# Scaling K alone by both inverse deviations, with every score matmul in fp32

## Chip, cores and metric

The kernel runs on all 8 cores of one Trainium2 chip. Each core computes one image of the batch, and the cores exchange nothing. The metric is the device time in microseconds of the slowest core; the kernel before takes 445.48 us (median of 3 runs, 445.08 to 446.26).

## What is computed

For each image x of 256 channels by 128 x 128 pixels (16384 pixels, "tokens"):

```python
u   = groupnorm(x, 32 groups)                        # per image
q   = (u + pos) @ Wq.T + bq                           # pos: sine position table
k   = LN_head((u + pos) @ Wk.T + bk) * gK + bK        # LN over the 32 channels of a head
v   = LN_head(u @ Wv.T + bv) * gV + bV                # 8 heads of 32 channels
S_h = k_h.T @ v_h / 16384                             # 32 x 32 a head, sum over all pixels
o   = LN_channels(2 * q @ S) * g_ln + b_ln
y   = x + o
```

The normalisation of K and V over a head means that each pixel and head has two standard deviations, one for K and one for V. A rotation of each head's 32 channels into 31 is folded into the weights, so K and V are computed with 31 columns a head, already without their mean; the 32nd column of each head in the buffers is free, and in the kernel before it holds 1.0, which carries the gains' and biases' terms through the same matmul.

## The kernel before

The image stays in SBUF (`x_image`, 2 halves of 128 channels by 32 groups of 512 pixels). A group is 4 rows of pixels, and a pair is half a group (256 pixels as 2 tiles of 128), so there are 32 groups and 64 pairs. The work has three stages.

**Stage 1** (to about 86 us): the image is loaded, DVE gathers statistics (L401), a few tables are turned and scaled, and the first groups are normalised and split into an f16 high part and an f16 low part, in place.

**Stage 2** (about 86 to 315 us), for each pair p, in this order:
- PE projects K and V: 12 f16 matmuls of 496 columns (L1043 to L1045), into one of three PSUM buffers. It waits for the evacuation of pair p-3.
- DVE evacuates (L483) into one of four buffers `kv`, adding a table. It waits for the projection of p and for the scores of p-4, which read the same buffer.
- ACT squares (L754), DVE sums the squares of each head (L512), ACT takes the root (L779), DVE the reciprocal (L517): 32 values a pixel (2 tiles, K and V, 8 heads).
- Then the pair is scaled. Even pairs, the first odd one and the last three pairs: POOL multiplies K and V in place, 992 elements a partition (L949). Pairs 3, 5 and so on up to 59 ("split" pairs, 29 of them, `is_split`; the count holds for pairs with p // 2 from 1 to 29): POOL scales V and K one after the other (L937), ACT rounds each to f16 (L728, L733), and POOL (L956, V) and DVE (L499, K) subtract to get the low f16 halves. Of the last three pairs DVE scales V (L525) and POOL K.
- PE multiplies: 4 fp32 matmuls (8 instructions in the trace, L1075) of 128 x 128 columns, or for split pairs 8 f16 matmuls (L1066) which take the high and low halves of two heads at once.

Each engine has its order written out by hand. PE issues the projection of p and then the scores of p-4. DVE's order in group g, with p = 2g, is: evacuate p; reciprocal of p-2; low half of K of p-3 (L499); sum of p-1; in three groups of four, while there are late groups left, the low half of a later group of the image (L473, `late_low`); reciprocal of p-1; evacuate p+1; sum of p. ACT's and POOL's orders are in `phase1_group` and in the loop at the end of POOL's program; POOL also makes the low halves of the second channels (L927, `low_second`), and the order of the last group is written out apart (`g == GROUPS - 1`).

**The passage** (about 303 to 320 us): the last pairs in small steps (L492, L765, L505); the f16 score sums are copied out of PSUM (`copy_split`, L773) and folded into the others by 16 small matmuls (`fold_split`, L1086); the sums are masked and multiplied with Wq's table. `keep_clock` issues matmuls whose result nobody reads.

**Stage 3** (from about 320 us to the end): for each group PE projects out with 24 f16 matmuls (L1104 to L1106), DVE adds and takes statistics, ACT normalises (L827), PE turns the result back (L1122), ACT applies gain and bias (L837), POOL adds the reloaded image (L965), and SP stores.

## Time and profile before

| | |
|---|---|
| median of 3 runs | 445.48 us |
| profiled execution, span of the slowest core (core 6) | 443.4 us |
| spans of the eight cores | 437.8 to 443.4 us |
| busy: PE, DVE, ACT, POOL | 353.5, 374.6, 322.6, 303.1 us |
| DMA moved | 68.58 MB |

The rows of a timeline give the start in us, the duration in us, the engine, the line, the operation, what it writes and reads, how many instructions, and in brackets how long the engine had been idle and what ended that. Two instructions of one engine overlap a little, so what an instruction costs its engine is the distance to the start of the next one, not its duration. PE's instructions are pipelined, so for PE only distances between starts are used.

### The profile page before, as it was taken

To read this page: it belongs to the slowest core of one execution; us is meant where nothing else is said; L and a number is where in the kernel's file an instruction comes from. 1 tells how busy PE (TensorE), PEld (TensorE's weight loads), DVE (VectorE), ACT (ScalarE), POOL (GpSimd) and SP (SyncE) were. 2 spreads that over 40 slices of the span, in tenths; PEclk is the share of its full clock that TensorE was granted. 3 is DMA by queue.
4 is the path that set the end of the run, shared out by engine and by line. 5 is a ranking of instruction groups with operands and counts; after the bars stand their busy time and mean duration, and the time that the engine had idled before them with its cause. 6 is when DMAs were issued, how large, how long until landed. Compare 5 with 4: busy or idle time off the path is not lost.

```text
span 443.4 us, 6998 instructions; the slowest of 8 cores (437.8 to 443.4 us)
## 1 busy us (share of the span) xinstructions
PE 353.5 (80%) x2420; PEld 241.9 (55%) x2420; DVE 374.6 (84%) x740; ACT 322.6 (73%) x639; POOL 303.1 (68%) x240
## 2 busy tenths in 40 slices
PE   3400233998898998989999989899799999999982
PEld 3400111454454554545454545455689999999971
DVE  0802999689999999999999999999488888888885
ACT  1001589398898888898889888674249999999993
POOL 2302436468998989999989899997206776666665
PEclk9855558799999999999999999999999999999997
DMA  7999970032221212121212222233256999999955
GB/s 216 303 317 321 334 256 1 1 92 68 71 79 60 92 48 91 48 92 49 91 47 94 63 77 73 66 88 99 95 143 217 302 292 302 306 300 314 292 196 189
DMA packets 39443, 68.58 MB, mean 155 GB/s; under 512 B 2128, under 2 KB 18512, under 8 KB 39408
## 3 DMA queue, kind: packets, MB, share of 16 engines
q1 hardware_dynamic: 39360, 68.01, 48.4%
q8 instruction: 19, 0.31, 0.3%
q14 instruction: 16, 0.13, 0.1%
q0 software_dynamic: 48, 0.13, 0.1%
HBM read 51.23 MB, written 16.90 MB: 154 GB/s over the span
## 4 chain that ended last, share of the span: by engine, by line
DVE 45%; ACT 24%; issue 15%; PE 11%; DMA 2%; POOL 1%; SPq 0%; DVEq 0%; ACTq 0%; POOLq 0%
DVE kv L483 13%; ACT sq L827 9%; ACT kv L837 9%; DVE ssum L512 9%; DVE kv L499 8%; DVE stats L401 4%; DVE rstd L517 3%; ACT u L700 3%; DMA x_image<-x_dram 2%; DVE x_image L473 2%; PE ps L1075 2%; PE ps L1045 2%; PE ps L1043 2%; PE ps L1044 2%; ACT ostd L824 2%
## 5 line engine op out<-in xcount | busy, mean ns | idle before, releaser
L1043 PE MATMUL ps<-wkv_hi,x_image 128*128 128x496 f16 x256 | 96.2, 376 | 6.2 <-POOL x_image L923 6.2
L1045 PE MATMUL ps<-wkv_hi,x_image 128*128 128x496 f16 x256 | 96.1, 375 | 0.0
L1044 PE MATMUL ps<-wkv_lo,x_image 128*128 128x496 f16 x256 | 96.1, 375 | 0.0
L965 POOL TENSOR_TENSOR x_image<-x_image,kv 128x1024 f32<-128x1024 f32 (+1 forms) x27 | 62.9, 2330 | 27.9 <-ACT kv L837 21.2
L949 POOL TENSOR_TENSOR kv<-kv,rstd 128x992 f32<-128x992 f32 (+1 forms) x35 | 76.3, 2181 | 6.7 <-DVE rstd L517 6.7
L483 DVE TENSOR_TENSOR kv<-ps,kvtab 128x992 f32<-128x992 f32 x63 | 72.6, 1153 | 3.7 <-PE ps L1075 2.2
L512 DVE TENSOR_REDUCE ssum<-sq 128x32 f32<-128x992 f32 x63 | 73.8, 1172 | 0.0
L937 POOL TENSOR_TENSOR sq<-kv,rstd 128x496 f32<-128x496 f32 x58 | 58.0, 1022 | 19.6 <-DVE rstd L517 19.6
L1104 PE MATMUL ps<-m_hi,x_image 128*128 128x256 f16 x256 | 69.8, 273 | 0.2 <-DVE m_lo L573 0.2
L1106 PE MATMUL ps<-m_hi,x_image 128*128 128x256 f16 x256 | 69.8, 273 | 0.0
L1105 PE MATMUL ps<-m_lo,x_image 128*128 128x256 f16 x256 | 69.8, 273 | 0.0
L754 ACT ACTIVATE sq<-kv 128x992 f32<-128x992 f32 x63 | 61.2, 1014 | 2.0 <-DVE kv L483 2.0
L827 ACT ACTIVATE sq<-sq,orstd 128x256 f32<-128x256 f32 x126 | 53.8, 497 | 7.8 <-DVE orstd L602 7.8
L700 ACT ACTIVATE u<-x_image,rowshift,grstd 128x128 f32<-128x128 f32 x116 | 48.3, 482 | 0.9 <-DVE rowshift L430 0.9
L401 DVE BATCH_NORM_STATS2 stats<-x_image 128x6 f32<-128x512 f32 x64 | 39.0, 677 | 11.3 <-DMA x_image<-x_dram 11.3
L594 DVE BATCH_NORM_STATS2 obn<-sq 128x6 f32<-128x256 f32 x128 | 44.6, 411 | 0.0
L837 ACT ACTIVATE kv<-ps,cst 128x512 f32<-128x512 f32 x62 | 44.2, 761 | 0.0
L589 DVE TENSOR_TENSOR sq<-ps,otab 128x512 f32<-128x512 f32 x64 | 41.3, 681 | 1.9 <-PE ps L1106 1.9
L1045 PEld LDWEIGHTS ps<-wkv_hi,x_image 128*128 128x128 f16 x256 | 25.2, 98 | 29.0 <-issue 1.0
L1043 PEld LDWEIGHTS ps<-wkv_hi,x_image 128*128 128x128 f16 x256 | 25.3, 99 | 28.6 <-issue 7.1
L1075 PEld LDWEIGHTS ps<-kv 128*128 128x128 f32 x280 | 36.4, 191 | 7.2 <-POOL kv L949 2.5
L1075 PE MATMUL ps<-kv 128*128 128x128 f32 x280 | 37.3, 276 | 2.2 <-POOL kv L949 1.6
(135 smaller groups left out, 626.4 us busy)
## 6 DMA issues: line engine op xcount, KB each, us to landing
x_image<-x_dram SPq DMA_DIRECT2D x60, 512.0 KB, 10.8
kvtab<-vrow_dram SPq DMA_DIRECT2D x32, 496.0 KB, 4.1
y_dram<-x_image SPq DMA_DIRECT2D x27, 512.0 KB, 4.9
kvtab<-x_dram SPq DMA_DIRECT2D x4, 512.0 KB, 4.2
y_dram<-kvtab SPq DMA_DIRECT2D x4, 512.0 KB, 4.8
kv<-wkv_dram SPq DMA_DIRECT2D x1, 512.0 KB, 5.7
y_dram<-x_image SPq DMA_DIRECT2D x2, 256.0 KB, 2.1
cst<-kept_dram SPq DMA_DIRECT2D x1, 489.5 KB, 7.5
```

Source lines behind the costliest of these rows:

```text
L483: dve.tensor_tensor(kept_places(kv[q][:]), heads(kv_ps[p % KVPS]), heads(kvtab[g % 2][:, 2 * h:2 * h + 2, 0:KV]), ALU.add).then_inc(kv_eva ...
L512: dve.tensor_reduce(ssum[:, p % KVR, :], squares(p)[:].rearrange("p (h d) -> p h d", d=DK)[:, :, 0:NR], AX.X, ALU.add).then_inc(summed, 1)
L827: ins = act.activation(z[i][:, t, :], z[i][:, t, :], ACT.Copy, scale=orstd[:, i, t:t + 1])
L837: ins = act.activation(wout[i][:, c, :], t_ps[i][:, c, :], ACT.Identity, bias=cols[:, 4, c:c + 1], scale=cols[:, 3, c:c + 1])
L949: pool.tensor_tensor(places, places, r.unsqueeze(len(places.shape) - 1).broadcast_to(list(places.shape)), ALU.mult).then_inc(scaled, 1)
L1043: pe.matmul(out, hi(c, g)[:, px], wkv_hi[:, c, :], start=c == 0, stop=False)
L1044: pe.matmul(out, hi(c, g)[:, px], wkv_lo[:, c, :], start=False, stop=False)
L1045: return pe.matmul(out, lo(c, g)[:, px], wkv_hi[:, c, :], start=False, stop=c == CH - 1)
L1075: mm = pe.matmul(s_ps[j], kv[q][:, t, C + j * P:C + (j + 1) * P], kv[q][:, t, j * P:(j + 1) * P], start=False, stop=False, skip_group_chec ...
L1104: pe.matmul(out, hi(c, g)[:, px], m_hi[:, c, :], start=c == 0, stop=False)
L1105: pe.matmul(out, hi(c, g)[:, px], m_lo[:, c, :], start=False, stop=False)
L1106: mm = pe.matmul(out, lo(c, g)[:, px], m_hi[:, c, :], start=False, stop=c == CH - 1)
```

## The change

The root of K's and of V's variance goes into the free 32nd column of each head of `kv` in place of the 1.0. DVE multiplies the two (2 tiles x 8 heads = 16 products a pixel), and takes the reciprocal of those 16. K, with its 32nd column, is multiplied by it: 512 elements a partition, contiguous in each head. V stays as it is. The product of the two columns and sums comes out as before: K' V = K V / (sK sV), the column of K becomes 1/sV, which with V gives V/sV, and so on. There are no ones to write, no f16 halves, no second set of score sums in PSUM and nothing to fold; the `fold` table leaves the constants. POOL scales pairs 0 to 60, DVE the last three. Everything else keeps its place.

```diff
@@ -82,7 +80,7 @@
 
 
 SETUP, NSETUP = _columns([("lrot", P), ("lone", P), ("wq", CH * C)])
-KEPT, NKEPT = _columns([("wqt", C), ("pos", P), ("cols", 9 * CH), ("unit", P + 1), ("blk8", P), ("mask", P), ("fold", 3 * TWO)])
+KEPT, NKEPT = _columns([("wqt", C), ("pos", P), ("cols", 9 * CH), ("unit", P + 1), ("blk8", P), ("mask", P)])
 
 
 def build(nc, x, wkv_in, kept_in, setup_in, vrow_dram, y):
...
 
             return sq[0] if p % 2 == 0 else sq[1 + p // 2 % 2]
 
-        def is_split(p):
-            return p % 2 == 1 and 1 <= p // 2 <= SPLITS
-
-        def split_number(p):
-
-            return p // 2
-
-        def split_parts(p, a):
-
-            blocks = slice(4 * a, 4 * a + 4)
-            src = squares(p)[:].rearrange("p (t b d) -> p t b d", t=2, d=TWO)[:, :, blocks, :]
-            out = kv[p % KVR][:].bitcast(F16).rearrange("p t (b s d) -> p t b s d", s=2, d=TWO)[:, :, blocks]
-            return src, out[:, :, :, 0, :], out[:, :, :, 1, :]
+        def std_places(p):
+
+            return kv[p % KVR][:].rearrange("p t (a h d) -> p t a h d", a=2, d=DK)[:, :, :, :, NR]
+
+        def both_scales(p):
+
+            return rstd[:, p % KVR, 0:2 * HEADS].rearrange("p (t h) -> p t h", t=2)
+
+        def both_stds(p):
+
+            return std[:, p % KVR, 0:2 * HEADS].rearrange("p (t h) -> p t h", t=2)
+
+        def k_heads(p):
+
+            return kv[p % KVR][:, :, 0:C].rearrange("p t (h d) -> p t h d", d=DK)
 
         def late_tiles(g):
 
...
@@ -514,39 +499,37 @@
 
             def inverse_std(p):
                 dve.wait_ge(std_ready, p + 1)
-                dve.reciprocal(rstd[:, p % KVR, :], std[:, p % KVR, :]).then_inc(rstd_ready, 1)
-
-            def scale_v(p):
-
-                q = p % KVR
+                place = std_places(p)
+                dve.tensor_tensor(both_stds(p), place[:, :, 0, :], place[:, :, 1, :], ALU.mult).then_inc(std_product, 1)
+                dve.wait_ge(std_product, p + 1)
+                dve.reciprocal(both_scales(p), both_stds(p)).then_inc(rstd_ready, 1)
+
+            def scale_last_k(p):
+
                 dve.wait_ge(rstd_ready, p + 1)
-                v = kept_places(kv[q][:, :, C:2 * C])
-                r = rstd[:, q, :].rearrange("p (t a h) -> p t a h", t=2, a=2)
-                dve.tensor_tensor(v, v, r[:, :, 1, :].unsqueeze(3).broadcast_to([P, 2, HEADS, NR]), ALU.mult
-                                  ).then_inc(last_v_scaled, 1)
+                k = k_heads(p)
+                dve.tensor_tensor(k, k, both_scales(p).unsqueeze(3).broadcast_to([P, 2, HEADS, DK]), ALU.mult
+                                  ).then_inc(last_scaled, 1)
 
             def phase1_group(g):
                 p = 2 * g
                 if g == GROUPS - 1:
                     evacuate(p)
                     inverse_std(p - 2)
-                    low_k(p - 3)
                     sum_squares(p - 1)
                     inverse_std(p - 1)
-                    scale_v(p - 1)
+                    scale_last_k(p - 1)
                     sum_squares(p)
                     evacuate_tiles(p + 1)
                     inverse_std(p)
                     sum_tiles(p + 1)
-                    scale_v(p)
+                    scale_last_k(p)
                     inverse_std(p + 1)
-                    scale_v(p + 1)
+                    scale_last_k(p + 1)
                     return
                 evacuate(p)
                 if g > 0:
                     inverse_std(p - 2)
-                if g > 2:
-                    low_k(p - 3)
                 if g > 0:
                     sum_squares(p - 1)
                     if late_group(g - 1) is not None:
...
                                ).then_inc(u1_ready, 1)
 
-            def high_v(p):
-
-                act.wait_ge(split_v_scaled, split_number(p))
-                src, high, _ = split_parts(p, 1)
-                act.copy(high, src).then_inc(v_hi, 1)
-
-            def high_k(p):
-                act.wait_ge(scaled, p + 1)
-                src, high, _ = split_parts(p, 0)
-                act.copy(high, src).then_inc(k_hi, 1)
-
...
@@ -747,10 +718,6 @@
                 if p % 2 == 0 and p >= 2:
 
                     act.wait_ge(summed, p - 1)
-                if p % 2 == 1 and p >= 7:
-
-                    act.wait_ge(k_lo, split_number(p - 4))
-                    act.wait_ge(v_lo, split_number(p - 4))
                 act.activation(squares(p)[:].rearrange("p (h d) -> p h d", d=DK)[:, :, 0:NR],
                                kv[p % KVR][:].rearrange("p t (h d) -> p (t h) d", d=DK)[:, :, 0:NR],
                                ACT.Square).then_inc(squared, 1)
@@ -758,25 +725,14 @@
             def square_tiles(p):
                 for t, ready, n, done in ((0, tile_evac, 1, tile_squared), (1, kv_evac, p + 1, squared)):
                     act.wait_ge(ready, n)
-                    if t == 0:
-
-                        act.wait_ge(k_lo, split_number(p - 4))
-                        act.wait_ge(v_lo, split_number(p - 4))
                     act.activation(squares(p)[:, 2 * C * t:2 * C * (t + 1)].rearrange("p (h d) -> p h d", d=DK)[:, :, 0:NR],
                                    kv[p % KVR][:, t, :].rearrange("p (h d) -> p h d", d=DK)[:, :, 0:NR],
                                    ACT.Square).then_inc(done, 1)
 
-            def copy_split():
-
-                act.wait_ge(split_done, 1)
-                for j in range(CH):
-                    ins = act.copy(s_split[:, j, :], split_ps[j])
-                ins.then_inc(split_copied, 1)
-
             def kv_std(p):
-                q = p % KVR
                 act.wait_ge(summed, p + 1)
-                act.activation(std[:, q, :], ssum[:, q, :], ACT.Sqrt, bias=eps[:, 1:2], scale=1.0 / DK).then_inc(std_ready, 1)
+                out, total = std_places(p), ssum[:, p % KVR, :].rearrange("p (t a h) -> p t a h", t=2, a=2)
+                act.activation(out, total, ACT.Sqrt, bias=eps[:, 1:2], scale=1.0 / DK).then_inc(std_ready, 1)
 
             def phase1_group(g):
                 p = 2 * g
...
 
-            pool.wait_ge(ql_ready, 1)
-            for t in kv:
-                pool.memset(t[:].rearrange("p t (h d) -> p t h d", d=DK)[:, :, :, NR:DK], 1.0)
-            for t in sq[1:3]:
-                ins = pool.memset(t[:].rearrange("p (h d) -> p h d", d=DK)[:, :, NR:DK], 1.0)
-            ins.then_inc(setup_done, 1)
...
 
             def scale_pair(p):
-                q = p % KVR
                 pool.wait_ge(rstd_ready, p + 1)
-                if is_split(p):
-
-                    r = rstd[:, q, :].rearrange("p (t a h) -> p t a h", t=2, a=2)
-                    for a, done in ((1, split_v_scaled), (0, scaled)):
-                        at = slice(a * C, (a + 1) * C)
-                        pool.tensor_tensor(kept_places(squares(p)[:].rearrange("p (t c) -> p t c", t=2)[:, :, at]),
-                                           kept_places(kv[q][:, :, at]),
-                                           r[:, :, a, :].unsqueeze(3).broadcast_to([P, 2, HEADS, NR]), ALU.mult).then_inc(done, 1)
-                    return
-                if p % 2 == 1:
-
-                    pool.memset(kv[q][:].rearrange("p t (h d) -> p t h d", d=DK)[:, :, :, NR:DK], 1.0)
-                r = rstd[:, q, :]
-                places = kv[q][:].rearrange("p t (h d) -> p (t h) d", d=DK)[:, :, 0:NR]
-                if p >= PAIRS - 3:
-
-                    places, r = (kept_places(kv[q][:, :, 0:C]), r.rearrange("p (t a h) -> p t a h", t=2, a=2)[:, :, 0, :])
-                pool.tensor_tensor(places, places, r.unsqueeze(len(places.shape) - 1).broadcast_to(list(places.shape)),
-                                   ALU.mult).then_inc(scaled, 1)
-
-            def low_v(p):
-
-                pool.wait_ge(v_hi, split_number(p))
-                src, high, low = split_parts(p, 1)
-                pool.tensor_tensor(low, src, high, ALU.subtract).then_inc(v_lo, 1)
+                k = k_heads(p)
+                pool.tensor_tensor(k, k, both_scales(p).unsqueeze(3).broadcast_to([P, 2, HEADS, DK]), ALU.mult
+                                   ).then_inc(scaled, 1)
 
             def residual(g):
                 pool.wait_ge(w_ready, g + 1)
...
@@ -978,13 +900,10 @@
             for g in range(GROUPS):
                 if g > 0:
                     scale_pair(2 * g - 2)
-                    scale_pair(2 * g - 1)
-                    if is_split(2 * g - 1):
-                        low_v(2 * g - 1)
+                    if g < GROUPS - 1:
+                        scale_pair(2 * g - 1)
                 if 1 <= g < GROUPS - 2:
                     low_second(g + 2)
-            scale_pair(PAIRS - 2)
-            scale_pair(PAIRS - 1)
             for g in range(GROUPS - 1):
                 residual(g)
                 if g == GROUPS - 4:
...
@@ -1057,35 +976,15 @@
 
             def scores(p):
                 q = p % KVR
-                if is_split(p):
-                    pe.wait_ge(k_lo, split_number(p))
-                    pe.wait_ge(v_lo, split_number(p))
-                    parts_kv = kv[q][:].bitcast(F16).rearrange("p t (a m d) -> p t a m d", a=2, d=2 * TWO)
-                    for t in range(2):
-                        for m in range(HEADS // 2):
-                            mm = pe.matmul(split_ps[m // 2][:, m % 2 * P:(m % 2 + 1) * P], parts_kv[:, t, 1, m, :],
-                                           parts_kv[:, t, 0, m, :], start=False, stop=False, skip_group_check=True)
-                    mm.then_inc(scored, 1)
-                    return
-                pe.wait_ge(scaled, p + 1)
-                if p >= PAIRS - 3:
-                    pe.wait_ge(last_v_scaled, p - (PAIRS - 4))
+                if p < PAIRS - 3:
+                    pe.wait_ge(scaled, p + 1)
+                else:
+                    pe.wait_ge(last_scaled, p - (PAIRS - 4))
                 for t in range(2):
                     for j in range(CH):
                         mm = pe.matmul(s_ps[j], kv[q][:, t, C + j * P:C + (j + 1) * P], kv[q][:, t, j * P:(j + 1) * P],
                                        start=False, stop=False, skip_group_check=True)
                 mm.then_inc(scored, 1)
-
-            def fold_split():
-
-                pe.wait_ge(split_copied, 1)
-                fold = param("fold")
-                for m in range(HEADS // 2):
-                    j, i = m // 2, m % 2
-                    for part in range(2):
-                        pe.matmul(s_ps[j][:, i * TWO:(i + 1) * TWO], fold[:, (1 - i) * TWO:(3 - i) * TWO],
-                                  s_split[:, j, (2 * i + part) * TWO:(2 * i + part + 1) * TWO],
-                                  start=False, stop=False, skip_group_check=True)
 
             def project_out(g):
                 i = g % 2
...
@@ -1152,13 +1050,7 @@
                 if p >= 4:
                     scores(p - 4)
             for p in range(PAIRS - 4, PAIRS):
-                if p == PAIRS - 2:
-                    fold_split()
                 scores(p)
-                if p == PAIRS - 3:
-
-                    pe.matmul(split_ps[1][:, 0:P], zero16[:], zero16[:], start=False, stop=False, skip_group_check=True
-                              ).then_inc(split_done, 1)
                 if p == PAIRS - 4:
 
                     pe.wait_ge(kv_evac, PAIRS - 2)
```

## Rows read from the trace of the kernel before

**Rows 1.** Stretches: busy us of each engine with counts, then PEclk, DMA share, GB/s

```profile
200.00:220.00 20.00, 18.79 (x112) 10.40 (x109) 19.37 (x23) 17.42 (x34) 18.02 (x15) 1.00 0.24 74
400.00:410.00 10.00, 10.00 (x94) 9.24 (x92) 8.78 (x36) 9.27 (x21) 6.62 (x4) 1.00 0.96 311
```

**Rows 2.** Waits from 120 to 300 us: waiter, releaser, total us, times, longest

```profile
PE ps L1066 <- DVE kv L499: 16.9, 26, 0.9
DVE kv L483 <- PE ps L1075: 1.9, 8, 0.2
```

**Rows 3.** Timeline, DVE: group 3's start, one group with late_low, next start

```profile
102.29 1.17 DVE L483 TENSOR_TENSOR kv<-ps,kvtab 128x992 f32<-128x992 f32 x1
...
196.33 1.17 DVE L483 TENSOR_TENSOR kv<-ps,kvtab 128x992 f32<-128x992 f32 x1
...
197.43 0.34 DVE L517 RECIPROCAL rstd<-std 128x32 f32<-128x32 f32 x1
...
197.69 1.45 DVE L499 TENSOR_TENSOR kv<-sq,kv 128x512 f16<-128x512 f32 x1
...
199.06 1.17 DVE L512 TENSOR_REDUCE ssum<-sq 128x32 f32<-128x992 f32 x1
...
200.15 1.25 DVE L473 TENSOR_TENSOR x_image<-u,x_image 128x512 f16<-128x512 f32 x1
...
201.32 0.34 DVE L517 RECIPROCAL rstd<-std 128x32 f32<-128x32 f32 x1
...
203.72 1.17 DVE L483 TENSOR_TENSOR kv<-ps,kvtab 128x992 f32<-128x992 f32 x1
```

**Rows 4.** Timeline, PE: first projection matmuls of pairs 5 and 6; one f16 score

```profile
93.92 0.37 PE L1043 MATMUL ps<-wkv_hi,x_image 128*128 128x496 f16 x1
...
97.31 0.37 PE L1043 MATMUL ps<-wkv_hi,x_image 128*128 128x496 f16 x1
...
199.19 0.62 PE L1066 MATMUL ps<-kv 128*128 128x128 f16 x8 [0.86 <-DVE kv L499]
...
199.65 0.37 PE L1043 MATMUL ps<-wkv_hi,x_image 128*128 128x496 f16 x1
```

**Rows 5.** Timeline: small DVE instructions, one beside a POOL instruction; a short reciprocal

```profile
79.19 0.16 DVE L416 TENSOR_TENSOR gsq<-gdev 128x1 f32<-128x1 f32 x1
79.21 1.16 POOL L923 TENSOR_TENSOR x_image<-u,x_image 128x512 f16<-128x512 f32 x1
79.38 1.00 DVE L418 TENSOR_TENSOR gvar<-gsq,mv 128x1 f32<-128x1 f32 x1
...
430.27 0.18 DVE L602 RECIPROCAL orstd<-ostd 128x4 f32<-128x4 f32 x1 [0.37 <-ACT ostd L824]
```

**Rows 6.** Timeline of the passage: steps between last full evacuation and last scores

```profile
303.40 1.19 DVE L483 TENSOR_TENSOR kv<-ps,kvtab 128x992 f32<-128x992 f32 x1 [0.25 <-PE ps L1075]
...
304.77 0.63 DVE L499 TENSOR_TENSOR kv<-sq,kv 128x512 f16<-128x512 f32 x1
...
305.62 0.61 PE L1066 MATMUL ps<-kv 128*128 128x128 f16 x8
...
311.32 1.25 DVE L505 TENSOR_REDUCE ssum<-sq 128x16 f32<-128x496 f32 x2 [0.86 <-ACT sq L765]
...
313.45 0.68 DVE L525 TENSOR_TENSOR kv<-kv,rstd 128x496 f32<-128x496 f32 x1
...
313.55 1.45 POOL L949 TENSOR_TENSOR kv<-kv,rstd 128x496 f32<-128x496 f32 x1
...
315.06 1.16 PE L1075 MATMUL ps<-kv 128*128 128x128 f32 x8 [0.63 <-POOL kv L949]
```

**Rows 7.** Timeline and stretch at the end: PE after its longest late gap

```profile
437.07 1.07 PE L1122 MATMUL ps<-cst,sq 128*128 128x128 f32 x8 [2.89 <-issue]
...
437.00:438.00 1.00, 0.93 (x8) 0.86 (x8) 0.00 (x0) 0.00 (x0) 1.00 (x1) 1.00 0.26 100
```

**Rows 8.** The page, DMA issues: KB each, us from issue to landing

```profile
cst<-kept_dram SPq DMA_DIRECT2D x1, 489.5 KB, 7.5
```

More of the change, by code:

```diff
@@ L67 @@
 U1R = 3
-SPLITS = (PAIRS - 6) // 2
-TWO = 2 * DK
 KVPS = 3
@@ L162, in build @@
         z = [s[:].rearrange("p (t c) -> p t c", t=GTILES) for s in sq[0:2]]
-        s_split = u0[0][:].rearrange("p (j c) -> p j c", j=CH)
         wout = [flat(t)[:, 0:CH * GPIX].rearrange("p (c t) -> p c t", c=CH) for t in kv[0:2]]
@@ L185, in build @@
         s_ps = [ps[:, 4 + j, 0:P] for j in range(CH)]
-        split_ps = [ps[:, 4 + j, P:P + 4 * TWO] for j in range(CH)]
         sv_ps = ps[:, 3, 0:CH * (P + 1)].rearrange("p (j d) -> p j d", j=CH)
@@ L263, in build @@
         lmat_ready = sem("lmat_ready")
-        setup_done = sem("setup_done")
         stats_done = sem("stats_done")
@@ L288, in build @@
         scaled = sem("scaled")
-        split_v_scaled = sem("split_v_scaled")
-        k_hi = sem("k_hi")
-        v_hi = sem("v_hi")
-        k_lo = sem("k_lo")
-        v_lo = sem("v_lo")
-        split_done = sem("split_done")
-        split_copied = sem("split_copied")
-        last_v_scaled = sem("last_v_scaled")
+        last_scaled = sem("last_scaled")
+        std_product = sem("std_product")
         scored = sem("scored")
@@ L493, in evacuate_tiles @@
                                       heads(kvtab[g % 2][:, 2 * h + t:2 * h + t + 1, 0:KV]), ALU.add).then_inc(done, 1)
-            def low_k(p):
-                dve.wait_ge(k_hi, split_number(p))
-                src, high, low = split_parts(p, 0)
-                dve.tensor_tensor(low, src, high, ALU.subtract).then_inc(k_lo, 1)
             def sum_tiles(p):
@@ L648, in _ @@
             normalise(2)
-            dve.wait_ge(setup_done, 1)
             dve.wait_ge(kadd_filled, 1)
@@ L786, in phase1_group @@
                     kv_std(p)
-                    copy_split()
                     square_tiles(p + 1)
@@ L803, in phase1_group @@
                     normalise(n, [t])
-                if g > 1:
-                    high_v(p - 1)
                 if late is not None:
                     high_first(late)
-                if g > 1:
-                    high_k(p - 1)
                 if g > 0:
@@ L1127, in _ @@
             group_norm_sums(0)
-            pe.wait_ge(setup_done, 1)
             for p in range(KVPS):
@@ L1212, in _tables @@
         "mask": np.kron(eye(P // DK), np.ones((DK, DK), f)),
-        "fold": np.tile(np.concatenate([np.zeros((TWO, TWO), f), eye(TWO), np.zeros((TWO, TWO), f)], axis=1), (2, 1)),
         "blk8": np.kron(eye(P // 8), np.full((8, 8), 0.125, f)),
```

## Prediction, made before the changed kernel was run

> **What bounds the kernel now.** I read the table of stretches first, because shares over the whole span mix three stages. In stage 2 DVE is busy 19.4 of 20 us, PE 18.8, POOL 18.0, ACT 17.4, with the clock at 1.00; in stage 3 PE is busy all the time [rows 1]. The change touches stage 2 and the passage behind it, so the next view is that of the waits in stage 2. PE waits for L499, DVE's half of the f16 split, 26 times and 16.9 us; DVE waits for PE only 8 times, 0.24 us each, in the groups that have no `late_low` [rows 2]. So DVE sets the pace, and PE stands close behind it. The timeline gives the pace: from group 3's evacuation at 102.29 to the last full one at 303.40 are 28 groups in 201.1 us, 7.18 us a group; one with `late_low` takes 203.72 - 196.33 = 7.39 us, and in it DVE has no gap [rows 3, 6]. The expected gain is therefore what DVE loses, but only down to the pace of the next engine.
>
> **DVE.** L499 costs the distance from its start to the next one, 199.06 - 197.69 = 1.37 us a group, and goes. Each of the two reciprocals costs 197.69 - 197.43 = 0.26 us now. Instead there is a product of 16 elements, a wait for it, and a reciprocal of 16. A dependent small instruction follows the one before by 79.38 - 79.19 = 0.19 us [rows 5]; with 16 elements and the strided reads I take 0.21. The reciprocal takes 0.34 us for 32 elements and 0.18 for 4, so 0.0057 an element and about 0.25 for 16: 0.09 less, and its step 0.17. The new pair of steps costs 0.21 + 0.17 + 0.02 = 0.40 us, 0.14 more than now. Bounds: a product below 0.19 isn't in the trace, so the step can't become cheaper than 0.10 more; at the top stands 1.00 us for a single-element product beside a POOL instruction [rows 5], that is 0.95 more. I take 0.14, because the product stands ahead of the scaling that it releases, so POOL is between instructions then (the rival below prices the opposite). A group with `late_low` becomes 7.39 - 1.37 + 2 x 0.14 = 6.30 us on DVE, one without it about 1.2 less [rows 3].
>
> **POOL and ACT.** POOL loses two scalings, a subtraction and half of the third scaling; what is left is two scalings of 512 elements and `low_second`, some 3.3 us of a 7 us group (a scaling of 496 took 1.45 us beside DVE's, the worst row, [rows 6]). ACT loses two roundings and was not last. Its roots are written with a stride; no row shows that alone. Between nothing and another 0.3 us each, ACT stays below DVE, so I take nothing. The wait of the squares for the f16 halves goes; what is late next there is nothing but the evacuation.
>
> **PE.** It exchanges 8 f16 matmuls for 4 fp32 ones in 29 pairs. The f16 scores cost 199.65 - 199.19 = 0.46 us; their eight instructions together last 0.62 us and the eight of an fp32 pair 1.16 [rows 4, 6], so fp32 costs about 0.5 more. A whole pair with fp32 scores, projection and all, costs 97.31 - 93.92 = 3.39 us at full clock with nothing waited for [rows 4]; so a group goes from about 6.3 to 2 x 3.39 = 6.78 us of pure PE work. This is more than DVE's 6.30. **PE becomes the bound**, at 6.78 us a group, and of DVE's saving of 1.09 us only some 0.4 count. Do PE's releases come in time? Count from the start of an even pair's evacuation, p = 2g, with the offsets of [rows 3]: the reciprocal of p-2 is ready at about 1.5 and POOL has scaled it before 3; PE wants it behind one pair and a projection more, at about 5.9. The reciprocal of p-1 is ready at about 4.2 and scaled by 5.5; PE wants it at about 9.3. The projection of p+3 wants the evacuation of p, done at 1.2, at 6.8. All have over 2.5 us of slack, so PE should run without a gap.
>
> **The Trainium skill against this step.** The granted clock is 1.00 in stage 2 with all eight cores at it [rows 1]. The Trainium skill, page "TensorE: Matmul & The Clock Gate", Part 1, warns that dense matmuls on three or more cores of a die can bring in a limiter that lowers the clock; here PE goes from 94% busy to about all. By the row it doesn't happen, and the price if it did is a rival below.
>
> **The sum.** The first projection of pair 5 starts at 93.92 and nothing that the change touches lies ahead of it on PE. Pairs 5 to 63, with the scores of 1 to 59, are 59 x 3.39 = 200.0 us, so the scores of 59 end at 293.9; before, they ended at about 306.2 [rows 4, 6]. The last full evacuation (pair 62) starts when the scores of 58 are done, at 293.9 - 3.39 = 290.5 instead of 303.40: **12.9 us**. In the passage, from there to the scores of pair 63 are now 315.06 - 303.40 = 11.66 us. L499 (0.6) goes; the 0.86 that DVE waited for the squares of the last pair goes, because ACT copied the f16 sums ahead of them; and POOL's scaling of 1.45 beside DVE's is replaced by DVE's alone, which ended at 313.45 + 0.68 = 314.13, 0.93 earlier [rows 6]. Four products are added, 4 x 0.14 = 0.56. The passage becomes 11.66 - 0.6 - 0.86 - 0.93 + 0.56 = 9.8 us: **1.8 us**. The 16 folding matmuls lay in PE's idle time and count nothing. The constants are 979 columns, 192 go, so a fifth of 489.5 KB: 96 KB at the head of a load, at the 311 GB/s that stage 3 shows [rows 1], **0.3 us**, bounded by 0 (if POOL's reduction there sets the end) and 1.5 (a fifth of its 7.5 us, [rows 8]). The ones that POOL wrote at 51 us lay in its idle time. Stage 3 begins from the last scores and its reloads from the last evacuations, which both move by about the same, so it shifts as it is.
>
> Total 15.0 us: 443.4 - 15.0 = 428.4 for the profiled span. The median lies 2.1 us above the span: **430.5 us**, 3.4% faster. Own range of this case 428 to 433: the fp32 pair at 3.39 or 3.40 (0.6 us), the passage within 1 us, the load.
>
> **Rivals.**
> - *Part of the gain stays with DVE.* DVE's two-input instructions on SBUF and POOL's shut each other out: the one-element product took 1.00 us instead of 0.16, from 79.38 to the end of POOL's at 80.37 [rows 5], and L499 took 1.45 beside POOL and 0.63 without [rows 3, 6]. (The Trainium skill, "GPSIMD Engine Reference", section 1 Specifications, says the SBUF interface is shared with VectorE instructions that have two SBUF inputs; the trace agrees.) For it: both products and `late_low` are such instructions, and PE is only 0.48 us a group above DVE. Against: POOL works half as long, and `late_low` has its wait already in the 6.30. If products wait in some groups, these take 7.0 instead of 6.78: up to 28 x 0.22 = 6 us, with the passage up to 9: 433 to 440.
> - *The other side: every product waits for POOL.* Then each costs 1.00 - 0.16 = 0.84 more, a group with `late_low` 6.30 + 1.68 = 7.98, the mean over three such and one without it about 7.7. That is 28 x (7.7 - 7.18) = 14.6 us more than now, less 2.1 of passage and load: 458 us. It turns the sign from about 0.6 us a product. Against it: POOL's only instruction that could still be running at the first product is `low_second`, which ends before the next group begins.
> - *PE's clock in stage 2.* Below a granted clock of 6.78 / 7.25 = 0.94 the whole gain is gone; nothing in the trace of this state shows it.
> - *PE's clock in the passage.* Without the folding PE has a gap of some 2.5 us before the scores of pair 62. A gap of 2.89 us at the end left the clock at 1.00 [rows 7]. (The same page of the Trainium skill, Part 1, says that the gate throttles an idle array; by that the gap could cost.) At half speed for 3 to 6 us PE loses 3 to 6 us: 433 to 437.
> - *Only stage 2 moves*, because stage 3 has DMA at 0.96 [rows 1] and waits for its reloads: they are issued by the same evacuations, so at most 2 us: 432.5.
>
> **Chances.** Forecast 0.66; part left with DVE 0.14; the clock in the passage 0.08; only stage 2 0.04; every product behind POOL 0.04; the clock in stage 2 0.02; something else 0.02. The range 427 to 438 holds the first, the clock in the passage, the small one and most of the second. A difference of 0.3%, 1.3 us, is about what this measurement can tell. Faster by more 0.92, the same 0.03, slower 0.05.
>
> **What would show it.** In the changed profile: stage 2 with PE at 20 of 20 us and DVE at some 17.5; evacuations of even pairs 6.78 us apart whatever `late_low` does; DVE's idle time before L483 released by PE's scores in every group; products of about 0.2 us, and none of 1 us; POOL about half busy; the last full evacuation at 290.5; 9.8 us from there to the last scores. Wrong if DVE shows no idle time, if PE waits for `kv`, or if PE's clock is below 1.00 between 90 and 320 us.

## The result, and the profile after

The changed kernel takes 434.86 us (median of 4 runs) against 445.80 of the kernel before: 0.975 times, 95% interval 0.9724 to 0.9775. One of its runs, 450.8 us, fell in the chip's slower state; here and below such runs count in the medians but not in the ratios. Timed again on another occasion (`e7`, below) it took 432.23 against 446.68, 0.968 (0.9653 to 0.9711). The forecast was 430.5, range 427 to 438: faster, by 3.4%, and measured are 2.5 to 3.2%. The narrower range of 428 to 433 holds only the second of the two medians.

The profiled execution of the changed kernel has a span of 433.6 us on its slowest core, again core 6. The page's shares of the span, the chain by engine, and the stretches of core 6 in stage 2 and in the passage (us busy of each engine, then the granted clock, DMA share and GB/s):

```profile
PE 362.2 (84%) x2403; PEld 259.4 (60%) x2403; DVE 334.5 (77%) x775; ACT 292.3 (67%) x579; POOL 200.9 (46%) x170
...
PE 52%; ACT 24%; DVE 10%; issue 10%; DMA 2%; POOL 1%; SPq 0%; ACTq 0%; DVEq 0%; POOLq 0%
...
200.00:240.00 40.00, 40.00 (x237) 25.18 (x237) 32.64 (x53) 31.02 (x59) 18.59 (x18) 1.00 0.25 77
...
300.00:302.00 2.00, 0.53 (x2) 0.53 (x3) 1.93 (x6) 0.35 (x1) 0.00 (x0) 0.71 0.76 182
302.00:304.00 2.00, 2.00 (x12) 2.00 (x11) 0.52 (x1) 0.00 (x0) 0.00 (x0) 0.50 0.90 342
304.00:306.00 2.00, 2.00 (x10) 1.35 (x9) 0.49 (x2) 0.00 (x0) 0.00 (x0) 0.50 0.03 8
```

PE is now busy all of stage 2 and carries half the chain; DVE, which was busy 97% of such a stretch [rows 1], has 18% to spare, POOL over half. The last three stretches are the surprise: in the passage the granted clock falls from 1.00 to 0.50 (0.71 is the mean of the stretch in which it falls), that is from 2.4 to 1.2 GHz.

DVE's waits for PE from 120 to 290 us (total, times, longest), and DVE's timeline in one group:

```profile
DVE kv L474 <- PE ps L985: 23.8, 25, 1.0
```

```profile
129.60 1.19 DVE L474 TENSOR_TENSOR kv<-ps,kvtab 128x992 f32<-128x992 f32 x1 [0.94 <-PE ps L985]
130.71 0.17 DVE L503 TENSOR_TENSOR std<-kv 128x16 f32<-128x16 f32 x1
130.92 0.25 DVE L505 RECIPROCAL rstd<-std 128x16 f32<-128x16 f32 x1
131.09 1.13 DVE L497 TENSOR_REDUCE ssum<-sq 128x32 f32<-128x992 f32 x1
132.13 0.71 DVE L464 TENSOR_TENSOR x_image<-u,x_image 128x512 f16<-128x512 f32 x1
132.83 0.19 DVE L503 TENSOR_TENSOR std<-kv 128x16 f32<-128x16 f32 x1
...
136.40 1.19 DVE L474 TENSOR_TENSOR kv<-ps,kvtab 128x992 f32<-128x992 f32 x1 [0.95 <-PE ps L985]
```

DVE waits for PE's scores in every group, 0.95 us, where it waited in 8 groups for 0.24 [rows 2]. The group takes 136.40 - 129.60 = 6.80 us. Product and reciprocal step on by 0.21 and 0.17 us, as forecast. `late_low` takes 0.71 instead of 1.25 us [rows 3].

The stages of all eight cores, from starts in their timelines: the variance of the second half (L416 before, L407 after), first and last full evacuation, masked sums, first projection out, end. From here on "the passage" is the way from the last full evacuation to the masked sums, and "the mixing" the way from there to the first projection out.

```
mean of 8 cores, us           before   changed  changed again
variance done at               76.70    77.73    75.70
to first evacuation             6.32     6.77     6.47
first to last evacuation      217.56   205.71   205.71
to the masked sums             12.96    11.75    11.53
to the first projection out     3.77     3.89     3.83
to the end                    123.41   123.69   123.51
from the variance to the end  364.02   351.81   351.05
```

From first to last evacuation the cores of the changed kernel agree to 0.02 us. When a core's variance is done spreads over 73 to 81 us in all kernels, and in 8 of the 12 profiles the slowest core is the one that is last there; so from here on kernels are compared by stage. The passage is 11.05 us on four cores of the changed kernel and 12.2 to 12.7 on cores 2, 3, 6 and 7.

### The profile page after: what moved, and what is told of

Read it like the earlier page. It is cut to its first block, busy times and chain, and to the rows that moved or that the text cites. A ratio compares the mean times of both kernels' runs of the same rounds, so it can differ in the third digit from the quotient of the medians.

```text
span 433.6 us, 6806 instructions; the slowest of 8 cores (424.5 to 433.6 us)
## 1 busy us (share of the span) xinstructions
PE 362.2 (84%) x2403; PEld 259.4 (60%) x2403; DVE 334.5 (77%) x775; ACT 292.3 (67%) x579; POOL 200.9 (46%) x170
## 4 chain that ended last, share of the span: by engine, by line
PE 52%; ACT 24%; DVE 10%; issue 10%; DMA 2%; POOL 1%; SPq 0%; ACTq 0%; DVEq 0%; POOLq 0%
PE ps L985 13%; PE ps L962 12%; PE ps L964 12%; PE ps L963 12%; ACT sq L778 9%; ACT kv L788 9%; DVE stats L392 4%; ACT u L682 3%; DMA x_image<-x_dram 2%; ACT ostd L775 2%; DVE orstd L585 1%; ACT x_image L696 1%; PE ps L947 1%; DVE obn L577 1%; DVE maxes L430 0%
## 5 line engine op out<-in xcount | busy, mean ns | idle before, releaser
L877 POOL TENSOR_TENSOR kv<-kv,rstd 128x512 f32<-128x512 f32 x61 | 64.0, 1050 | 111.3 <-DVE rstd L505 111.3
L721 ACT ACTIVATE sq<-kv 128x992 f32<-128x992 f32 x63 | 64.2, 1021 | 25.9 <-DVE kv L474 25.8
L985 PEld LDWEIGHTS ps<-kv 128*128 128x128 f32 x512 | 68.4, 196 | 11.3 <-DVE kv L511 3.4
L497 DVE TENSOR_REDUCE ssum<-sq 128x32 f32<-128x992 f32 x63 | 72.6, 1152 | 0.0
L985 PE MATMUL ps<-kv 128*128 128x128 f32 x512 | 69.0, 280 | 2.7 <-DVE kv L511 2.7
L735 ACT ACTIVATE kv<-ssum,eps 128x32 f32<-128x32 f32 x64 | 22.0, 344 | 32.0 <-DVE ssum L497 31.2
```

Of the source, the lines that this page charges most:

```text
L497: dve.tensor_reduce(ssum[:, p % KVR, :], squares(p)[:].rearrange("p (h d) -> p h d", d=DK)[:, :, 0:NR], AX.X, ALU.add).then_inc(summed, 1)
L721: act.activation(squares(p)[:].rearrange("p (h d) -> p h d", d=DK)[:, :, 0:NR], kv[p % KVR][:].rearrange("p t (h d) -> p (t h) d", d=DK)[: ...
L985: mm = pe.matmul(s_ps[j], kv[q][:, t, C + j * P:C + (j + 1) * P], kv[q][:, t, j * P:(j + 1) * P], start=False, stop=False, skip_group_chec ...
```

## Experiments

**e1: fill the gap of the passage.** Theory: the clock falls because PE is idle ahead of the scores of pair 62.

```diff
-                    keep_clock(2, (0, 2, 6)[(PAIRS - 3) % KVPS])
+                    keep_clock(2 if p < PAIRS - 3 else 13, (0, 2, 6)[(PAIRS - 3) % KVPS])
```

> The changed kernel with 13 instead of 2 matmuls that nobody reads behind the scores of pair 61, that is 2.3 us more of PE work in the gap of 3.2 us before the scores of pair 62. Theory (the idle array lost its clock there): the granted clock stays at 1.00 from 90 us to stage 3 on all eight cores, the way from the last full evacuation to the masked sums takes 11.05 us on all of them (12.2 to 12.7 on four of them in the changed kernel), and the time falls from 434.9 to about 432.3, because the slowest core no longer pays 1.6 us there, 0.5 in the mixing and about 0.5 in stage 3. Rival (the clock falls for another reason, or the gap is not what does it): some cores still at 12.2 to 12.7 us, time 434.9 or more, since the added matmuls then run at half clock in front of the scores.

Measured: 432.77 us, 0.970 (0.9645 to 0.9753). The passage takes 11.04 to 11.06 us on all eight cores, the mixing 3.77, clock 1.00, also on the two cores that came into stage 2 late (7.31 and 7.44 us from the variance to the first evacuation; what that means is told at e7). PE and the clock of one of them, core 2, around the filled gap:

```profile
296.90 2.88 PE L947 MATMUL ps<-wkv_hi 128*128 128x496 f16 x13
300.21 2.27 PE L985 MATMUL ps<-kv 128*128 128x128 f32 x16 [0.43 <-DVE kv L511]
...
298.00:300.00 2.00, 1.78 (x9) 0.63 (x7) 1.97 (x6) 1.08 (x3) 0.00 (x0) 1.00 0.41 54
300.00:302.00 2.00, 1.79 (x14) 1.65 (x15) 1.20 (x4) 0.00 (x0) 0.00 (x0) 1.00 0.98 353
```

`e6` below has the same filling, and there too all eight cores keep the clock. With the gap 7 of 16 cores lose it (here and in `e7`), without it 0 of 16: in this kernel it is PE's idle gap that costs the clock. The median doesn't show the gain, as the changed kernel's is 434.86 on one occasion and 432.23 on another. These are the rows of the gap in the changed kernel, core 6, which lost it:

```profile
298.14 0.58 PE L947 MATMUL ps<-wkv_hi 128*128 128x496 f16 x2
300.85 0.35 ACT L735 ACTIVATE kv<-ssum,eps 128x32 f32<-128x32 f32 x1 [0.87 <-DVE ssum L490]
301.47 3.49 PEld L985 LDWEIGHTS ps<-kv 128*128 128x128 f32 x16 [3.23 <-DVE kv L511]
301.47 3.78 PE L985 MATMUL ps<-kv 128*128 128x128 f32 x16 [2.74 <-DVE kv L511]
```

and the same instructions on core 0, which kept it, after the same gap:

```profile
294.42 0.58 PE L947 MATMUL ps<-wkv_hi 128*128 128x496 f16 x2
297.75 2.26 PE L985 MATMUL ps<-kv 128*128 128x128 f32 x16 [2.75 <-DVE kv L511]
```

3.78 against 2.26 us for the scores of pairs 62 and 63. With the mixing, that is about 2.1 us on cores 3 and 6 (12.66 - 11.05 and 4.28 - 3.77), and 1.1 to 1.2 on cores 2 and 7, whose clock is back before the mixing. A cost in stage 3 isn't shown: it takes 123.69 us on the mean here and 123.69 in e1, where every core kept its clock.

**e2 and e8: one half of the change.** All scores in fp32, but K and V scaled apart as before. The edit, in the kernel before, with the waits and calls of the halves taken out:

```diff
         def is_split(p):
-            return p % 2 == 1 and 1 <= p // 2 <= SPLITS
+            return False
...
-                if p == PAIRS - 2:
-                    fold_split()
```

> The kernel before with every score in fp32 and no folding, but K and V still scaled each by its own inverse deviation (POOL, 992 elements), with the ones in the free column and no product: one half of the change alone. Theory (in stage 2 only the removed f16 split counts, and PE's fp32 pair of 3.40 us sets the pace): first to last full evacuation 205.7 us as in the changed kernel, PE busy all the time; the passage about 0.9 longer for POOL's last scaling beside DVE's and 0.6 shorter for the products, 11.4 us; in all within 1 us of the changed kernel. Rival (the single scaling is what made it fast): POOL has 2 x 2.3 + 1.2 us a group and shuts DVE out, so a group takes over 6.8 and up to 7.2 us, first to last evacuation up to 217 us, time 440 or more.

Measured: 431.91 us in a single run, first to last evacuation 205.60 on all cores, passage 11.36 on all, clock 1.00. Stage 2 is even 0.1 us shorter than in the changed kernel. DVE and POOL in one of its groups:

```profile
180.67 0.34 DVE L517 RECIPROCAL rstd<-std 128x32 f32<-128x32 f32 x1
...
181.09 1.86 POOL L933 TENSOR_TENSOR kv<-kv,rstd 128x992 f32<-128x992 f32 x1 [1.01 <-DVE rstd L517]
181.97 1.52 DVE L473 TENSOR_TENSOR x_image<-u,x_image 128x512 f16<-128x512 f32 x1
...
186.36 1.19 DVE L483 TENSOR_TENSOR kv<-ps,kvtab 128x992 f32<-128x992 f32 x1 [0.47 <-PE ps L1059]
```

`late_low` waits for POOL (1.52 against 0.71 us), yet DVE still idles 0.47 us for PE. The single scaling saves work that nobody waited for.

> All scores in fp32 with two separate scalings, as in the single look that gave 431.9 us, now timed against the changed kernel on the same chip. Theory (the single scaling is worth nothing in stage 2, 0.3 us in the passage, and costs the clock there): first to last full evacuation 205.6, passage 11.36 on all eight cores with the clock at 1.00, time 432 to 433, 1.5 to 2.5 us below the changed kernel. Rival (the single look was luck in stage 1's spread of start times): equal to the changed kernel within 0.5 us.

Measured: 433.49 us, 0.970 (0.9672 to 0.9736), against 432.23 of the changed kernel beside it; it was expected 1.5 to 2.5 us below. Stage 2 takes 205.60 again, but five of eight cores lost the clock this time, after a gap of 1.83 us (passage 11.9 to 12.2). The two can't be told apart by their times, and the half that I thought safe for the clock isn't.

**e3: make PE lighter.** What lies behind the bound?

```diff
-                pe.matmul(out, hi(c, g)[:, px], wkv_lo[:, c, :], start=False, stop=False)
-                return pe.matmul(out, lo(c, g)[:, px], wkv_hi[:, c, :], start=False, stop=c == CH - 1)
+                return pe.matmul(out, hi(c, g)[:, px], wkv_lo[:, c, :], start=False, stop=c == CH - 1)
```

> The changed kernel with two instead of three matmuls of a projection (the product of the high parts is left out, so K and V are wrong): PE has 1.67 us less in a group. Theory (PE is the bound of stage 2, DVE next): a group falls from 6.81 us to DVE's own sum, 5.8 us with the low half of a later group and about 5.2 without, so first to last full evacuation goes from 205.7 to about 175 us and the time to about 405; DVE has no idle time released by PE any more. Rival (another chain of waits holds 6.8): first to last evacuation stays near 205.

The low halves of the image are what is left out here, not the product of the high halves as the expectation says; PE's work is the same either way. Measured: 404.32 us in a single run, first to last evacuation 178.2 on the mean. DVE has no wait for PE left between 120 and 260 us:

```profile
181.75 1.18 DVE L474 TENSOR_TENSOR kv<-ps,kvtab 128x992 f32<-128x992 f32 x1
...
182.85 0.18 DVE L503 TENSOR_TENSOR std<-kv 128x16 f32<-128x16 f32 x1
...
185.01 0.19 DVE L503 TENSOR_TENSOR std<-kv 128x16 f32<-128x16 f32 x1 [0.65 <-ACT kv L735]
...
187.54 1.18 DVE L474 TENSOR_TENSOR kv<-ps,kvtab 128x992 f32<-128x992 f32 x1
...
193.33 1.18 DVE L474 TENSOR_TENSOR kv<-ps,kvtab 128x992 f32<-128x992 f32 x1
...
199.12 1.18 DVE L474 TENSOR_TENSOR kv<-ps,kvtab 128x992 f32<-128x992 f32 x1
```

The evacuations of even pairs stand 5.79 us apart, 1.0 below PE's 6.80. The two groups from 187.54 on have `late_low` and no gap; the prediction had 6.30 for such a group. The group before them has no `late_low` and takes 5.79 as well, as DVE waits 0.65 us for ACT's root in it. That is why 178.2 us came and not the expected 175: the next bound is DVE's own work in three groups of four, and DVE and ACT by turns in the fourth.

**e4: make DVE heavier.** The product is made three times.

```diff
+                for n in range(2):
+                    dve.wait_ge(std_product, 3 * p + 1 + n)
+                    dve.tensor_tensor(both_stds(p), place[:, :, 0, :], place[:, :, 1, :], ALU.mult).then_inc(std_product, 1)
-                dve.wait_ge(std_product, p + 1)
+                dve.wait_ge(std_product, 3 * p + 3)
```

> The changed kernel with the product of the two deviations made three times, each waiting for the one before: about 0.44 us more for DVE a pair, 0.88 a group. Theory (DVE is off the path in stage 2 and has about 1 us a group to spare): first to last full evacuation 205.7 to 206.2 us; the passage 4 x 0.44 = 1.8 longer on cores that keep their clock, 12.8 us. Rival (DVE's sum is on the path): 30 groups x 0.88 = 26 us more. By the way it shows whether the longer gap in the passage takes the clock from more cores.

Measured: 435.56 us in a single run; first to last evacuation 205.71 to 205.73. The 0.88 us a group vanish in DVE's idle time, of which some is still left:

```profile
180.83 1.19 DVE L474 TENSOR_TENSOR kv<-ps,kvtab 128x992 f32<-128x992 f32 x1 [0.49 <-PE ps L988]
181.94 0.18 DVE L503 TENSOR_TENSOR std<-kv 128x16 f32<-128x16 f32 x1
182.16 0.41 DVE L506 TENSOR_TENSOR std<-kv 128x16 f32<-128x16 f32 x2
```

The passage becomes 13.81 to 13.99 us, where 12.8 was expected, and now all eight cores are below full clock there (0.80 to 0.91 on the mean of the passage); PE's gap is 3.20 us.

**e5: is it the folding that kept the clock before?**

```diff
-                for m in range(HEADS // 2):
-                    j, i = m // 2, m % 2
-                    for part in range(2):
-                        pe.matmul(s_ps[j][:, i * TWO:(i + 1) * TWO], fold[:, (1 - i) * TWO:(3 - i) * TWO],
-                                  s_split[:, j, (2 * i + part) * TWO:(2 * i + part + 1) * TWO],
-                                  start=False, stop=False, skip_group_check=True)
+                pe.matmul(s_ps[0][:, 0:TWO], fold[:, TWO:3 * TWO], s_split[:, 0, 0:TWO],
+                          start=False, stop=False, skip_group_check=True)
```

> The kernel before with 1 instead of 16 folding matmuls in the passage (so the f16 score sums are left out of the result, all but one block). The folding took 2.0 us of PE between the scores of pairs 61 and 62. Theory A (it is the length of PE's gap that takes the clock, and the folding is what kept it short): PE's gap ahead of the scores of pair 62 grows from under 0.6 to about 2.4 us, between the 1.83 us that never cost the clock on eight cores and the 2.75 that did on four of eight, so the clock falls on none to three cores; passage 12.96 us where it holds. Theory B (the drop comes from the heavier fp32 work of stage 2 ahead of the gap, not from the gap): no core loses its clock whatever the gap.

Measured: all eight cores lost the clock, passage 13.5 to 14.0 instead of 12.96. PE of core 6 there:

```profile
308.05 1.16 PE L1075 MATMUL ps<-kv 128*128 128x128 f32 x8 [0.94 <-POOL kv L949]
309.76 1.16 PE L1075 MATMUL ps<-kv 128*128 128x128 f32 x8
311.71 0.43 PE L1083 MATMUL ps<-u,cst 128*128 128x64 f32 x2 [0.32 <-ACT u L773]
314.18 3.56 PE L1075 MATMUL ps<-kv 128*128 128x128 f32 x16 [2.04 <-DVE kv L525]
```

The direction is theory A's: folding work that "counts nothing" held the clock, and theory B falls, as this kernel has the lighter stage 2. The number isn't: a gap of 2.04 us cost it on 8 of 8 cores here, one of 1.83 on 5 of 16 in e2 and e8, one of 2.75 on 7 of 16 in the changed kernel and `e7`, one of 3.20 on 8 of 8 in e4. The longest gap alone doesn't decide.

**e6: fill the gap of stage 1 too**, on top of e1:

```diff
+            for n in (15, 11, 7):
+                pe.wait_ge(stats_done, 2 * GROUPS - n)
+                keep_clock(7, 5)
             pe.wait_ge(stats_done, 2 * GROUPS - 3)
```

> The changed kernel with the gap in the passage filled by 13 matmuls and a second gap filled too: in stage 1, from 70 to 76 us, where PE waits for the last statistics, three times 7 matmuls that nobody reads, each at a fixed count of statistics. Theory: the way from the variance to the first evacuation, now 5.75 us on cores whose clock is up in time and 6.4 to 7.4 on the others, becomes 5.75 on nearly all cores, which gives up to 1 us on the slowest one: 431.7 us, against 432.8 with the passage alone. Rival (the spread there comes from elsewhere, or the added matmuls hold up the group normalisation): no gain, or 1 to 2 us more.

This failed. From the variance to the first evacuation it is 6.4 to 7.9 us, 7.28 on the mean, against 6.54 in e1; the clock ahead of stage 2 is lower, not higher. What it does to the time stays open, as its four runs spread from 431.79 to 458.78 us. Why matmuls spread thinly make it worse wasn't looked into.

**e7: the changed kernel again.**

> The changed kernel once more, unaltered, on the same chip as its variants. Theory: 434 to 435.5 us, with the passage at 12.2 to 12.7 us on some cores and 11.05 on the others, not the same ones as in the first profile, since it is chance which core's gap costs the clock. Rival (it is tied to certain cores, or was a single event): cores 2, 3, 6 and 7 again, or none.

Measured: 432.23 us, below the expected 434 to 435.5. Below 1.00 are cores 1, 3 and 4 this time, so it isn't tied to core numbers. In both profiles of the changed kernel together, the seven cores that take 7.09 to 7.39 us from the variance to the first evacuation lose the clock 206 us later in the passage, and the nine that take 5.75 to 6.61 don't. That is no rule: with two scales it is the other way round in e8, where the five cores that lose it took 5.86 and the three that keep it 6.77 to 7.07, and in e2 four cores with 5.86 kept it. Which cores are hit isn't explained.

**e9 and e10: use what the change freed.** PE is the bound at 6.80 us, DVE and POOL have room; so the f16 halves come back on top of the single scaling, with POOL instead of DVE subtracting, into the squares' buffer. The edit is that of e10; e9 has `p % 2 == 1` in `is_split`.

```diff
+        def is_split(p):
+            return p % 4 == 3 and 1 <= p // 2 <= SPLITS
...
+            src = kv[p % KVR][:].rearrange("p t (b d) -> p t b d", d=TWO)[:, :, blocks, :]
+            out = squares(p)[:].bitcast(F16).rearrange("p t (b s d) -> p t b s d", t=2, s=2, d=TWO)[:, :, blocks]
...
+                    if is_split(2 * g - 1):
+                        low_part(2 * g - 1, 1, v_hi, v_lo)
                 if 1 <= g < GROUPS - 2:
                     low_second(g + 2)
+                if g > 0 and is_split(2 * g - 1):
+                    low_part(2 * g - 1, 0, k_hi, k_lo)
```

> The changed kernel's single scaling and the f16 halves together: the 29 odd pairs 3 to 59 are scaled on K alone, then ACT rounds K and V to f16 halves in the squares' buffer, POOL (not DVE) subtracts both, and PE uses 8 f16 matmuls as in the kernel before, with copy and folding in the passage. PE's work falls to about 6.34 us a group, POOL's rises from 3.3 to 2 x 1.05 + 3 x 1.16 = 5.6, DVE keeps its 5.79. Theory (PE alone is the bound and DVE can spare the waits for POOL): a group takes 6.34 to 6.4 us, first to last full evacuation about 192 to 194 us, the passage some 1.5 us longer for the copy than 11.05, time 420 to 422. Rival (DVE's two-input instructions wait behind a POOL that is busy for most of the time, up to 0.8 us each and three a group): DVE becomes the bound again at 6.8 to 7.5 us, first to last evacuation 206 to 225, time 433 or more.

Measured: 434.05 us, 0.9745 (0.9722 to 0.9768); first to last evacuation 207.4. The rival holds. In one group of e9:

```profile
184.40 1.18 DVE L496 TENSOR_TENSOR kv<-ps,kvtab 128x992 f32<-128x992 f32 x1
185.06 1.18 POOL L917 TENSOR_TENSOR x_image<-u,x_image 128x512 f16<-128x512 f32 x1
185.49 0.78 DVE L525 TENSOR_TENSOR std<-kv 128x16 f32<-128x16 f32 x1
186.17 1.17 POOL L929 TENSOR_TENSOR sq<-kv,sq 128x512 f16<-128x512 f32 x1
...
187.29 1.06 POOL L922 TENSOR_TENSOR kv<-kv,rstd 128x512 f32<-128x512 f32 x1
187.40 0.45 PEld L1040 LDWEIGHTS ps<-sq 128*128 128x128 f16 x8 [1.27 <-POOL sq L929]
...
187.52 1.38 DVE L486 TENSOR_TENSOR x_image<-u,x_image 128x512 f16<-128x512 f32 x1
```

The product of 16 elements waits for POOL to end (0.78, in the next group 1.15 us, against 0.18), `late_low` takes 1.38, and PE waits for POOL's low halves, its weight loads 1.27 us and its matmuls 0.79. This is the prediction's rival of DVE behind POOL, made real.

> As the last one, with only every second odd pair (3, 7 and so on to 59, 15 of them) through the f16 halves. PE 6.80 and 6.34 by turns, 6.57 on the mean; POOL 3.3 and 5.6. Theory: 28 x 0.23 = 6.4 us less than 205.7, about 199.3; passage as in the last one; time about 427. Rival (DVE waits for POOL): the groups with halves take 6.8 or more and nothing is gained in stage 2, and the passage costs 1.5: 434 to 436.

Measured: 428.91 us, 0.9624 (0.9602 to 0.9647), where the changed kernel has 0.968 and 0.975: first to last evacuation 201.7 instead of 205.71. Of the 6.4 us that PE saves 4.0 arrive. By the profile PE is still busy 40.00 of 40 us, but its weight loads wait for POOL's halves in ten places, and some ten of the 64 products take 0.7 to 1.1 us; what the other 2.4 us go to wasn't worked out. The passage is 11.08 us in both variants on cores that keep the clock, so copying the f16 sums cost nothing there.

One core of eight in e10 and two in e9 lost it all the same, though with the folding back PE has no idle time above 0.40 us there, and 0.75 in all. Core 5 of e10:

```profile
290.29 2.00 PE L1061 MATMUL ps<-u,cst 128*128 128x64 f32 x16 [0.35 <-ACT u L743]
292.69 3.68 PE L1050 MATMUL ps<-kv 128*128 128x128 f32 x16 [0.40 <-DVE kv L533]
...
292.00:294.00 2.00, 1.60 (x9) 1.47 (x9) 1.67 (x5) 0.35 (x1) 0.00 (x0) 0.71 0.88 292
```

So filling with the folding isn't as good as e1's filling (0.43 to 0.45 us idle, no core of 16), and idle time isn't all that counts.

## Why the prediction came out as it did

Span of core 6: 443.4 - 433.6 = 9.8 us, where 15.0 were forecast. The 5.2 us, term by term:
- **PE becomes the bound, at 6.78 us a group: right**, 6.80 measured. Shown by e3 (PE lighter: 27 us less) and e4 (DVE heavier: nothing). The size of the pair was off by 0.016 us: from pair 5's start at 95.29 to the last full evacuation at 292.84 are 58 pairs of 3.406, not 3.39. With 0.1 us more ahead of pair 5 that is 1.1 us of the stage's 12.9; 11.8 came.
- **DVE 6.30 us: too high**, 5.79. Product and reciprocal were right to 0.01 us. What I missed is that `late_low`'s 1.25 us held a wait for POOL, which I had noted ("has its wait already in the 6.30") and didn't take out though I had halved POOL's work. It cost no time in the sum, since PE covers it; it would have in a kernel where DVE stays the bound.
- **The passage 1.8 us shorter: right where the clock holds** (12.96 to 11.05, 1.9), **wrong on the slowest core**, 12.97 to 12.66. The step that failed is "the 16 folding matmuls lay in PE's idle time and count nothing", and with it the 8% given to the rival of the clock. The evidence for 8% was one row, a gap of 2.89 us that left the clock at 1.00 [rows 7], and it was read one microsecond too short. The next stretches of the same trace are

```profile
438.00:439.00 1.00, 0.14 (x2) 0.00 (x0) 0.82 (x2) 0.00 (x0) 0.10 (x1) 0.93 1.00 377
439.00:440.00 1.00, 0.00 (x0) 0.00 (x0) 1.00 (x2) 0.00 (x0) 0.00 (x0) 0.50 0.33 123
```

The clock fell 1.8 us after that gap had ended, and on all eight cores it fell 1.6 to 2.2 us after it. PE was idle again by then, so the gap need not be the cause, but the row never showed such a gap to be harmless: in e8 the clock fell 2.0 to 2.3 us after the 1.83 us gap had ended, although PE was at work again for most of that time. And in e5 2.04 us took it on eight cores. The rival's price of 3 to 6 us was too high: it was 1.6 us in the passage and 0.5 in the mixing. The Trainium skill's page "TensorE: Matmul & The Clock Gate", Part 1, which I had weighed against that row, says that the default is the throttled state and activity releases it; the fall to 0.50 around PE's gap agrees.
- **The load 0.3 us, and stage 1 as it was: not seen.** Variance was done 0.8 us later on core 6 (1.1 with the 0.3) and the first evacuation another 0.4. The mean over the cores is 1.0 us later in one profile and 1.0 earlier in the other, so this is as large as the spread of stage 1 from run to run, and 0.3 us can't be seen in it.
- **Stage 3 as it was: about right**, 0.5 us longer on core 6 (123.78 against 123.32). The mean of the eight cores rose by 0.3, and e1, with the clock kept, has the same mean; the cause is open.
- **The clock in stage 2: right**, 1.00 with PE busy all the time on eight cores.
- **Products behind POOL: right to be small here**: no product of the changed kernel takes over 0.3 us. e9 shows the mechanism.

Stage 2 1.1, the passage 1.5, the mixing 0.5, stage 3 0.5, the variance 1.1 and the first evacuation 0.4 make 5.1 of the 5.2 us. The time lies in the range partly by its width: it reached up to 438 to hold the rival of the clock, and that rival, given 8%, is what happened. Without the spread of stage 1, from the variance to the end on the mean of the eight cores, 12.2 us came in one profile and 13.0 in the other, of the 12.9 + 1.8 = 14.7 forecast there.

What I hadn't asked is which half of the change brings the gain. By e2 it is the removal of the f16 halves alone (205.60); the single scaling by both deviations adds 0.3 us in the passage and nothing in stage 2. Its worth may be the room on POOL that e10 uses; halves in every fourth pair with two scalings weren't tried, so that isn't shown.

## What to carry to other kernels

When the engine that sets the pace is relieved, work out the pure time of the next one from a stretch where it ran without waits; the gain ends there, and here only 0.4 of 1.1 us a group was to be had. Then spend what the change has freed on the new bound, in doses: f16 halves in 15 pairs gained 4.0 us in stage 2, in 29 pairs they lost 1.7. Matmuls in an idle stretch of PE are not free to remove: look at what they do for the clock, on all cores. And when a row is to show that a gap left the clock alone, read the stretches behind the gap too.

## What the runs showed of the hardware

- A two-input instruction of DVE on SBUF waits for the end of the two-input POOL instruction in progress, however short it is itself: in e9 a product of 16 elements that takes 0.18 us alone ended at 185.49 + 0.78 = 186.27, as POOL's did at 185.06 + 1.18 = 186.24; others took up to 1.15 us.
- PE's granted clock, once fallen to 0.50, stays there through several us of work: 16 fp32 score instructions took 3.78 us against 2.26. It can fall up to 2.3 us after the gap has ended (e8), and without any gap above 0.40 us (3 of 16 cores in e9 and e10). The same gap costs it on some cores and not on others; which quantity decides stays open.
